# Pair interactions on one core: moving six multiplies and four row sums a tile to GpSimd, with other loads, sum delays and ending

### What is the reference?

```python
rows, cols = np.triu_indices(num_fields, k=1)
p = feat_emb[:, rows, :]
q = feat_emb[:, cols, :]
pij = jnp.einsum('bpe,dpe,bpd->bp', p, kernel, q)
return pij @ W.T + b
```

### Which lines change?

Six plain units of each tile, all in the three "in" groups, are copied out of PSUM by ScalarE (`take_out`) and multiplied by GpSimd. Four of the 32 batch units of each tile are added up by GpSimd, in six halving steps each; ScalarE adds the others in four parts of four activations in place of two parts of eight. The kernel matrix is loaded in pieces of other sizes, the first three of them ahead of the constants, and each constant has a semaphore of its own. The sums stand ten units behind the products in place of eight (six in place of four for "in" groups, five in place of four between banks). In the last tile, four output parts (before: two) run beside units, the first output half is saved with its bias ahead of the end and its last part added to it by VectorE, and one group in place of two is left unfolded.

```diff
-POOL_UNITS = ()
-
-SUMMED_BY_POOL = ()
+POOL_UNITS = ((6, 1), (6, 3), (11, 1), (11, 3), (19, 1), (19, 3))
+
+SUMMED_BY_POOL = (3, 12, 20, 23)
...
-KERNEL_LOADS = [1, 2, 3, 2, 3, 4, 4, 6, 6]
+KERNEL_LOADS = [1, 1, 2, 2, 3, 4, 4, 6, 8]
...
-LAG = {"quad": 8, "in": 4, "bank": 4}
+LAG = {"quad": 10, "in": 6, "bank": 5}
...
-LAST_UNFOLDED = (P - 2, P - 1)
+LAST_UNFOLDED = P - 1
...
-LAST_Y = {107: 0, 113: 1}
+LAST_Y = {76: (0, 0), 104: (0, 1), 110: (1, 0), 121: (1, 1)}
+LAST_Y_SAVED = max(at for at, (o, _) in LAST_Y.items() if o == 0) + 2
...
-            known = [k for k in Y_PARTS[1] if k != SUM_BANKS - 1]
             for g in remaining[:-2]:
-                sum_group(last, g)
-            pe.wait_ge(products_ready, products_by(False, last, N - 3))
+                sum_round(last, g, 0)
+            sum_round(last, P - 1, 0)
+            sum_round(last, remaining[-2], 0)
+            sum_round(last, P - 1, 1)
             pe.wait_ge(turned_saved, TILES)
-            for k in known:
-                y_part(1, k, k == known[0])
             pe.wait_ge(y_parts_done, parts)
-            for k in known:
-                if k not in LAST_Y.values():
-                    y_part(0, k, False)
-            for g in remaining[-2:]:
-                sum_group(last, g)
+            y_part(1, BANKS - 1, False)
+            y_part(0, BANKS - 1, True)
             pe.wait_ge(sums_saved, SUM_BANKS * TILES)
-            for o in range(2):
+            for o in (1, 0):
                 y_part(o, SUM_BANKS - 1, False).then_inc(last_y_ready, 1)
...
+            dve.wait_ge(y_saved, 2 * TILES - 1)
+            dve.wait_ge(last_y_ready, 2)
+            nc.vector.tensor_tensor(last_y_sb[0], last_y[0], last_y_sb[0], ALU.add).then_inc(last_y_added, 1)
...
-            load_k(0)
-            act.dma_start(sel_sb[:], sel).then_inc(consts_landed, 16)
-            act.dma_start(bias_sb[:], bias).then_inc(consts_landed, 16)
-            act.dma_start(ident_sb[:], ident).then_inc(consts_landed, 16)
-            for a in range(1, len(KERNEL_LOADS)):
+            for a in range(3):
+                load_k(a)
+            act.dma_start(sel_sb[:], sel).then_inc(sel_landed, 16)
+            for a in range(3, len(KERNEL_LOADS)):
                 load_k(a)
             act.dma_start(wt_sb[:], wt).then_inc(w_landed, 16)
-            act.wait_ge(consts_landed, 48)
+            act.dma_start(ident_sb[:], ident).then_inc(ident_landed, 16)
+            act.dma_start(bias_sb[:], bias).then_inc(bias_landed, 16)
...
-                    for part in range(2):
-                        if at - 1 - 2 * part >= 0 and ORDER[at - 1 - 2 * part] in BATCH_UNITS:
-                            m = BATCH_UNITS.index(ORDER[at - 1 - 2 * part])
+                    if t == TILES - 1 and at == LAST_Y_SAVED:
+                        save_y(t, 0)
+                    for part, behind in enumerate((1, 2, 2, 3)):
+                        if at >= behind and ORDER[at - behind] in BATCH_UNITS:
+                            m = BATCH_UNITS.index(ORDER[at - behind])
                             if m not in SUMMED_BY_POOL:
                                 sum_batch_unit(t, m, part)
             save_sums(TILES - 1, SUM_BANKS - 1)
-            act.wait_ge(y_stored, 32 * (TILES - 1))
             wait_fold(act, TILES - 1, P - 3)
-            for o in range(2):
-                act.wait_ge(last_y_ready, o + 1)
-                nc.scalar.activation(last_y_sb[o], last_y[o], ACT.Identity, bias=bias_sb[:, o:o + 1]).then_inc(y_saved, 1)
+            act.wait_ge(last_y_ready, 1)
+            nc.scalar.activation(last_y_sb[1], last_y[1], ACT.Identity, bias=bias_sb[:, 1:]).then_inc(y_saved, 1)
```

More of the change, by code:

```diff
@@ L160, in folded @@
 def folded(t, g):
-    return GROUPS[g][0] == "quad" and not (t == TILES - 1 and g in LAST_UNFOLDED)
+    return GROUPS[g][0] == "quad" and not (t == TILES - 1 and g == LAST_UNFOLDED)
 def by_pool(g, i):
@@ L321, in bass_pair_interactions @@
         y_ps = ctx.enter_context(nc.psum_tensor("y_ps", [128, COLS], F32))
-        last_y = (y_ps[:, :], terms[(N * TILES - 3) % TERM_RING][:, 0, :])
+        last_y = (terms[(N * TILES - 3) % TERM_RING][:, 0, :], y_ps[:, :])
         last_y_sb = (y_sb[:, :], seconds[:, (P * TILES - 3) % SECOND_RING, 0, :COLS])
-        consts_landed = sem("consts_landed")
+        sel_landed = sem("sel_landed")
+        ident_landed = sem("ident_landed")
+        bias_landed = sem("bias_landed")
         w_landed = sem("w_landed")
@@ L348, in bass_pair_interactions @@
         last_y_ready = sem("last_y_ready")
+        last_y_added = sem("last_y_added")
         y_stored = sem("y_stored")
@@ L471, in _ @@
                 load_quad(t + 1, 6, True)
-            sp.wait_ge(y_saved, 2 * TILES - 1)
+            sp.wait_ge(last_y_added, 1)
             sp.dma_start(out[0, TILES - 1], last_y_sb[0]).then_inc(y_stored, 16)
@@ L523, in half_turn @@
                     wait_slot(n)
+                    if t == 0:
+                        pe.wait_ge(ident_landed, 16)
                     pe.wait_ge(batch_units_summed, units_summed(False, len(BATCH_UNITS) * (t + 1) - 1))
@@ L571, in half_sums, with sum_round @@
                     sum_rows(t, g, c, slice(64, 128), 64, False).then_inc(rounds_summed, 1)
-            def sum_group(t, g):
+            def sum_round(t, g, c):
                 nonlocal rounds
@@ L577, in sum_group @@
                     wait_fold(pe, t, g)
+                elif c == 0:
+                    pe.wait_ge(products_ready, products_by(False, t, POS[g, GROUP - 2]))
                 else:
@@ L581, in sum_group @@
                 wait_bank(t, g)
-                for c in range(1 if folded(t, g) else 2):
-                    sum_rows(t, g, c, slice(0, 128), 0, True).then_inc(rounds_summed, 1)
-                    rounds += 1
+                sum_rows(t, g, c, slice(0, 128), 0, True).then_inc(rounds_summed, 1)
+                rounds += 1
             def wait_saved(t, k):
@@ L624, in beside @@
                 if t == TILES - 1 and at in LAST_Y:
-                    of, item = t, ("y", 0, LAST_Y[at])
+                    of, item = t, ("y", *LAST_Y[at])
                 elif of == TILES - 1 and item[0] == "y":
@@ L641, in _ @@
                     if (t, at) == (0, min(SLOTS)):
-                        pe.wait_ge(consts_landed, 48)
+                        pe.wait_ge(sel_landed, 16)
                     begun = beside(t, at)
@@ L734, in sum_batch_unit @@
                         act.wait_ge(terms_ready, N * (t - 1) + POS[TURN] + 1)
-                for e in range(8):
-                    pair = home(t, g, i)[:, part, EMB * e:EMB * e + EMB]
-                    at = 16 * (g - P) + 8 * part + e
+                for e in range(4 * part, 4 * part + 4):
+                    pair = home(t, g, i)[:, e // 8, EMB * (e % 8):EMB * (e % 8) + EMB]
+                    at = 16 * (g - P) + e
                     done = nc.scalar.activation(pair, pair, ACT.Copy, accum_out=batch_sums[:, i, at:at + 1])
-                if part == 1:
+                if part == 3:
                     done.then_inc(batch_units_summed, 1)
@@ L762, in save_y @@
                     act.wait_ge(y_stored, 16 * (2 * t + o))
-                act.wait_ge(y_parts_done, BANKS * (2 * t + o + 1))
+                act.wait_ge(y_parts_done, BANKS * 2 * t + (BANKS * (o + 1) if t < TILES - 1 else BANKS - 2))
+                if 2 * t + o == 0:
+                    act.wait_ge(bias_landed, 16)
                 nc.scalar.activation(y_sb[:, :], y_ps[:, :], ACT.Identity, bias=bias_sb[:, o:o + 1]).then_inc(y_saved, 1)
-                act.wait_ge(y_saved, 2 * t + o + 1)
-                act.dma_start(out[o, t], y_sb[:, :]).then_inc(y_stored, 16)
-            load_k(0)
-            act.dma_start(sel_sb[:], sel).then_inc(consts_landed, 16)
-            act.dma_start(bias_sb[:], bias).then_inc(consts_landed, 16)
-            act.dma_start(ident_sb[:], ident).then_inc(consts_landed, 16)
-            for a in range(1, len(KERNEL_LOADS)):
+                if t < TILES - 1:
+                    act.wait_ge(y_saved, 2 * t + o + 1)
+                    act.dma_start(out[o, t], y_sb[:, :]).then_inc(y_stored, 16)
+            for a in range(3):
+                load_k(a)
+            act.dma_start(sel_sb[:], sel).then_inc(sel_landed, 16)
+            for a in range(3, len(KERNEL_LOADS)):
                 load_k(a)
             act.dma_start(wt_sb[:], wt).then_inc(w_landed, 16)
-            act.wait_ge(consts_landed, 48)
+            act.dma_start(ident_sb[:], ident).then_inc(ident_landed, 16)
+            act.dma_start(bias_sb[:], bias).then_inc(bias_landed, 16)
             for t in range(TILES):
```

### What does the profiler show before the change?

The page is one execution under the profiler, slowest core; times in us unless marked ns, Lnnn a source line. Parts: engine busy times, 40 slices in busy tenths (PEclk is TensorE's granted clock), DMA queues, the critical chain, the costliest instruction groups (busy, mean ns, idle before and its releaser), DMA issues.

```text
span 598.8 us, 26146 instructions
## 1 busy us (share of the span) xinstructions
PE 579.0 (97%) x10320; PEld 269.5 (45%) x10320; DVE 566.3 (95%) x496; ACT 505.9 (84%) x4121; POOL 358.8 (60%) x82
## 2 busy tenths in 40 slices
PE   4999999999999999989999999998999999999996
PEld 1334345345544546434454554533555454533452
DVE  3999999999999999999999999999999999999991
ACT  0399999999089999999639999999926999999981
POOL 1664737764976473673787365666487746376630
PEclk9899999999999999999999999999999999999999
DMA  8995051407301325033800403321650050600000
GB/s 341 420 412 190 3 190 62 138 24 284 126 20 38 143 74 195 3 143 124 281 23 20 153 29 118 149 92 54 217 208 3 21 178 3 230 3 3 3 3 36
DMA packets 13515, 71.24 MB, mean 119 GB/s; under 512 B 1872, under 2 KB 1872, under 8 KB 10832
## 3 DMA queue, kind: packets, MB, share of 16 engines
q1 hardware_dynamic: 10512, 58.99, 27.2%
q10 hardware_dynamic: 2880, 10.58, 4.4%
HBM read 67.47 MB, written 2.10 MB: 116 GB/s over the span
## 4 chain that ended last, share of the span: by engine, by line
PE 96%; DMA 2%; issue 1%; ACTq 0%; ACT 0%
PE terms L514 72%; PE sums L550 18%; PE y_ps L606 4%; DMA k_sb<-in_k 2%; PE terms L616 1%; PE terms L529 1%; PE y_ps L616 0%; ACT seconds L799 0%; ACTq L771 0%; ACT pair_sums L745 0%; ACT pair_sums L751 0%; ACTq L770 0%; ACTq L769 0%; ACTq L719 0%
## 5 line engine op out<-in xcount | busy, mean ns | idle before, releaser
L738 ACT ACTIVATE batch_products<-batch_products 128x64 f32<-128x64 f32 x2048 | 489.5, 241 | 16.7 <-DVE batch_products L679 14.1
L712 POOL TENSOR_TENSOR firsts<-firsts,seconds 128x2048 f32<-128x2048 f32 x78 | 358.6, 4599 | 220.9 <-DVE seconds L679 220.9
L514 PE MATMUL terms<-x_sb,k_sb 64*32 64x512 f32 x5888 | 448.8, 597 | 10.1 <-DMA k_sb<-in_k 8.7
L738 ACT ACTIVATION_READ_ACCUMULATOR batch_products<-batch_products 128x1 f32 x2048 | 384.5, 188 | 0.0
L514 PEld LDWEIGHTS terms<-x_sb,k_sb 64*32 64x32 f32 x5888 | 153.8, 106 | 191.7 <-issue 87.6
L550 PE MATMUL sums<-firsts,sel_sb 64*32 64x512 f32 (+1 forms) x1456 | 215.1, 593 | 5.0 <-issue 4.8
L679 DVE TENSOR_TENSOR firsts<-terms,quad_x 128x1024 f32<-128x1024 f32 x160 | 194.7, 1217 | 13.0 <-PE terms L514 12.6
L679 DVE TENSOR_TENSOR seconds<-terms,quad_x 128x1024 f32<-128x1024 f32 x160 | 194.6, 1216 | 1.4 <-PE terms L514 0.7
L514 PE MATMUL terms<-k_sb,x_sb 64*32 64x512 f32 x2048 | 176.6, 591 | 0.0
L679 DVE TENSOR_TENSOR batch_products<-terms,batch_x 128x1024 f32<-128x1024 f32 x128 | 155.7, 1217 | 4.8 <-PE terms L514 4.2
L514 PEld LDWEIGHTS terms<-k_sb,x_sb 64*32 64x32 f32 x2048 | 56.4, 106 | 59.2 <-issue 28.7
(11 more groups left out here) (12 smaller groups left out, 17.3 us busy)
## 6 DMA issues: line engine op xcount, KB each, us to landing
inner_x<-in_x_in SPq DMA_DIRECT2D x12, 2048.0 KB, 8.6
x_sb<-in_x SPq DMA_DIRECT2D x32, 512.0 KB, 4.5
quad_x<-in_x_quads SPq DMA_DIRECT2D x24, 512.0 KB, 5.3
batch_x<-in_x_batch SPq DMA_DIRECT2D x4, 1024.0 KB, 7.2
k_sb<-in_k ACTq DMA_DIRECT2D x2, 1536.0 KB, 35.9
k_sb<-in_k ACTq DMA_DIRECT2D x2, 1024.0 KB, 27.6
k_sb<-in_k ACTq DMA_DIRECT2D x2, 768.0 KB, 16.7
out_y<-y_sb ACTq DMA_DIRECT2D x6, 256.0 KB, 4.4
```

Source lines behind the costliest of these rows:

```text
L514: mm = pe.matmul(terms[n % TERM_RING][32 * q:32 * q + 32, h, :], fixed, moving, start=True, stop=True, tile_position=(64 * h, 32 * q), ski ...
L712: nc.gpsimd.tensor_tensor(first, first, second, ALU.add).then_inc(folds_ready, 1)
L738: done = nc.scalar.activation(pair, pair, ACT.Copy, accum_out=batch_sums[:, i, at:at + 1])
```

### What were the times without the change?

| | before |
|---|---|
| median of 3 runs | 600.66 us |
| the profiled execution, its own time | 600.78 us |
| its span in the profile | 598.8 us |
| granted TensorE clock, mean | 0.997 |
| TensorE matmul busy | 579.0 us (97%), 10,320 instructions |
| VectorE busy | 566.3 us (95%), 496 instructions |
| ScalarE busy | 505.9 us (84%), 4,121 instructions |
| GpSimd busy | 358.8 us (60%), 82 instructions |
| HBM traffic | 116 GB/s over the span |

### Faster or slower?

New time over old: 1.0083, so slower.

The changed kernel takes 605.62 us (median of 4 runs) against 600.79 us before: ratio 1.0083, 95% interval 1.0066 to 1.0101, so it is slower by 0.8%. The profiled execution took 605.95 us, its span 603.9 us.

A forecast was written before the change was run, and what follows sets the result against it. The prediction took VectorE to set the pace in the steady part, with TensorE 3% behind as the next limit. From 600.7 us it took 13 (steady part), 3 (start) and 2.5 (end), giving 582 us, range 574 to 592.

The forecast's parts named there:

- Start and end: Both ends of the run: 3 us gained at the first kernel loads and 2.5 us at the last output parts and copies.
- The earlier and smaller kernel loads: At the start, the second kernel load, issued some 1.7 us earlier and half as long, should give 3 us.
- The shorter ending: At the end, two output parts shrink by half and one of two last copies runs beside the other: 2.5 us.
- Half of the forecast's working of the end: At the end, two output parts in the chain, 2.78 + 0.86 us, were to shrink by half.
- The other half: At the end, one of the two last copies was to run beside the other, within the 2.5 us.
- The work moved: Over the run, ScalarE hands over 61 us and takes on 29; GpSimd takes on 119 us, reaching 478 us.
- The steady part: In the steady 530 us, 27 us of multiplies leave VectorE, TensorE gives back some 15 us; 13 us gained.
- So I expect the TensorE limit nearly reached: In the steady part, the gain nearly uses up TensorE's wait of 4 us in 140: 13 us gained.
- The strongest way to a slower end: Copies queue behind ScalarE's batch sums, holding a term buffer; GpSimd's folds come late: 2 us a copy, about 612 us; slower 0.07.
- GpSimd's folds: In the slower case, GpSimd's folds come late behind its new work; no size of their own.

### Why was the prediction wrong?

The prediction was 582 us, faster; the measured time is 605.6 us, slower than 600.8.

*Start and end, right in size.* The earlier and smaller kernel loads were put at 3 us; the multiplies of the first tile run 2.97 us earlier. The shorter ending was put at 2.5 us; it is 2.7 us by the two traces. Half of the forecast's working of the end held: the output parts in the last chain fell from 5.6 to 3.5 us. The other half, that one of the two last copies would run beside the other, was worth nothing, since before the change one of them already ran beside TensorE; what left the chain is the copy of sums at 593.03 us, so this part of the size was luck. The kernel before (start us, us, engine, what):

```profile
593.03 0.59 ACT pair_sums L745
593.62 0.04 issue
593.66 1.06 PE y_ps L616 x8
594.73 0.90 PE terms L616 x8
```

*The work moved, right in size.* ScalarE was put at 506 - 61 + 29 = 474 us busy and measured 467.5; GpSimd at 478 and measured 470.4. A copy takes 1.0 us, a GpSimd product 2.39 us, the six steps of a batch unit 3.3 us together. Neither engine is full over the span of 603.9 us.

*The steady part, wrong: 13 us gained was forecast, and some 10.5 us were lost* (4.8 us slower in all, in spite of the 5.7 us won at both ends). VectorE, which does most of the multiplies, was to be relieved until TensorE, 3% behind it, became the limit. The step that failed is "So I expect the TensorE limit nearly reached". It took TensorE's slack as an average over 140 us, 4 us in 140, and let the multiplies taken away draw on it anywhere. They are taken away in three short stretches of each tile, about the "in" groups, and there two things stand against it.

1. *The main cause of the slower time is that ScalarE's copies come late and hold a PSUM buffer.* A copy queues on ScalarE behind sums of batch units and starts 0.5 to 2.15 us after its unit's terms are done, where VectorE's read starts 0.45 us after them in the median. With three buffers TensorE makes two more units and then stops: one copy that ended 3.14 us after its unit's terms kept it idle 0.61 us. With the six products a tile given back to VectorE the kernel takes 595.58 us: they cost 10.0 us. With three of four of ScalarE's batch-unit activations left out in three tiles, so that copies start there within 0.28 us, it takes 595.76 us, and VectorE's idle time about these stretches falls by 2.5 to 2.7 us a tile, 8.0 of the 9.9 us gained; the other 1.8 us are a wait for a late copy of sums. In the kernel before, the products alone cost 21 us. The Trainium skill, "PSUM — Partial Sum Buffer", section "Engine vs sequencer instructions", says that ScalarE's queue is strictly first in, first out; the trace agrees, in the copy that starts at 376.81 us when the last of the queued activations ends, 2.15 us after its terms are done.

2. *The gain did not come even with prompt copies, because TensorE is full right there.* Already in the kernel before, 17 units about the second of these groups took 19.8 us, of which TensorE's 368 instructions need 19.8 and VectorE's multiplies 19.2: the slack of 3% lay elsewhere. With ScalarE's load cut, so that the copies are prompt, the same units took 20.3 us, and 12 units about the first group 13.2 us, of which TensorE's instructions need 12.9; in that tile 6.4 us of the 6.8 us of VectorE work saved turned idle. With half of the columns of TensorE's sums and output parts left out as well in two tiles, one of them fell from 143.5 to 137.9 us, and the kernel to 584.83 us. VectorE set the pace on average, at 1.13 us a unit, but with a sum beside a unit TensorE takes 1.7 us (32 instructions at 0.0538) for it in place of 0.86 us, so in a short stretch TensorE can be the slower one.

*The strongest way to a slower end was named right*, copies behind ScalarE's batch sums holding term buffers, and was given 0.07. It was priced at 2 us a copy, 612 us; by the run with ScalarE's load cut it is 2.7 us a tile, 0.45 us for each of six copies, as most of a late copy passes while TensorE makes the two other units. GpSimd's folds, the other half of that sentence, played no part that these runs show: in the changed kernel's trace VectorE waits 51.2 us for TensorE and never for a fold. The chance was too small: that ScalarE is nearly full while it adds batch units was read as load and not as a queue in front of a copy that others wait for.

*What stays open.* With the products given back to VectorE, the rest of the change gains 5.4 us, about what start and end give. Within it, less waiting for sums at units 94 to 103 (1.5 to 0.6 us in tile 1) stands against more at the turn of tiles (1.3 to 1.7 us); the later sums, GpSimd's batch units and ScalarE's four parts were not taken apart. With prompt copies and halved sums 4.0 us of idle time stay about the three groups in one tile, against 0.8 before, and their cause stays open; halved sums were not run without the products.

### What carries over to other kernels?

Before taking work from the engine that sets the pace, work out in the same few microseconds what the next engine needs: a slack of 3% on average may be none in the stretch where the work is taken out. A reader of a shared ring of buffers must be judged by how soon it can start, not by how busy it is; here a copy that stood behind 2 us of other work on its engine held the producer, though that engine was busy only 77% of the span. Where a change has several parts, the part that moves the most work is the one to run by itself: here the rest of the change gained 0.8% and that part cost 10 us.

### What did the runs show of the hardware?

GpSimd's extra load did not slow VectorE: with GpSimd busy 60% of the span before and 78% after, the mean multiply takes 1,216 and 1,218 ns. The Trainium skill, "GPSIMD Engine Reference", section "1. Specifications", says that the two share their SBUF interfaces and that VectorE instructions in a two-port mode or with two SBUF inputs contend. These multiplies read one operand from PSUM and one from SBUF, and the trace agrees. GpSimd's cost by width was the other surprise, lower than my 4 us for the six steps: 1,287 ns for 512 elements a partition, 742 for 256, 462 for 128, 322 for 64, 240 for 32 and 216 for 16.
